# The four head masks of the context move from VectorE to GpSimd

### What is the reference?

```python
def _L0_xattn_ref(q, k, v):          # q: (32, 64, 256), k = v = ctx: (32, 64, 64)
    QH, KVH = (32, 8)
    D, G = E // QH, QH // KVH        # D = 8, G = 4
    qh = q.reshape(b, s, KVH, G, D).transpose(0, 2, 3, 1, 4)
    kh = k.reshape(b, s, KVH, D).transpose(0, 2, 1, 3)
    vh = v.reshape(b, s, KVH, D).transpose(0, 2, 1, 3)
    scores = jnp.einsum('bkgsd,bktd->bkgst', qh, kh) * (1.0 / jnp.sqrt(jnp.float32(D)))
    attn = jax.nn.softmax(scores, axis=-1)
    out = jnp.einsum('bkgst,bktd->bkgsd', attn, vh)

x = _layernorm(x + _L0_attn_ref(x, ...))
x = _layernorm(x + _L0_xattn_ref(x, ctx_512, ctx_512))
x = _layernorm(x + _L0_ffn_ref(x, ...))
```

### Which lines change?

The function that makes the four masked copies is taken out of VectorE's list and put into GpSimd's, in each case right behind the subtraction of the same tile. The operation, its operands and its semaphore waits are the same; no other list changes.

```diff
-            def spread_context(t):                       # in VectorE's block
-                dve.wait_ge(c_ready, at(t, c_ready, 1))
-                if t > 1:
-                    dve.wait_ge(eB_ps, at(t - 1, eB_ps, 0))
-                for h in range(4):
-                    last = V.tensor_scalar(cs[:, t % 2, :, :, h], c_part[:].rearrange("p (c b t) -> p c b t", c=2, b=2),
-                                           cst[:, C_MASKB + h:C_MASKB + h + 1], None, ALU.mult)
-                last.then_inc(cs_ready, 1)
...
                 if t1 is not None:
                     mean_variance(t1, stA, bnA, varA_ready)
-                    spread_context(t1)
...
+            def spread_context(t):                       # in GpSimd's block
+                pool.wait_ge(c_ready, at(t, c_ready, 1))
+                if t > 1:
+                    pool.wait_ge(eB_ps, at(t - 1, eB_ps, 0))
+                for h in range(4):
+                    last = G.tensor_scalar(cs[:, t % 2, :, :, h], c_part[:].rearrange("p (c b t) -> p c b t", c=2, b=2),
+                                           cst[:, C_MASKB + h:C_MASKB + h + 1], None, ALU.mult)
+                last.then_inc(cs_ready, 1)
...
                     add_rope(t1)
                 if t2 is not None:
                     context_parts(t2)
+                    spread_context(t2)
                 if t4 is not None:
                     square_scores(t4)
                 if t1 is not None:
                     qk_low(t1)
```

More of the change, by code:

```diff
@@ L777, in _ @@
             largest_w13(3)
-            spread_context(0)
             largest_of_all()
@@ L799, in _ @@
             rope_part(2, 1)
-            spread_context(1)
             att_out_scale(1)
@@ L844, in _ @@
             gated(0, 2)
-            spread_context(2)
             h_low(0, 0)
@@ L1498, in _ @@
             context_parts(0)
+            spread_context(0)
             add_rope(1)
@@ L1503, in _ @@
             context_parts(1)
+            spread_context(1)
             add_rope(2)
@@ L1507, in _ @@
             context_parts(2)
+            spread_context(2)
             x1_low(1)
@@ L1546, in _ @@
             context_parts(15)
+            spread_context(15)
             rstd(15, varA_ready, stA, epsA, powA, rstdA_ready)
```

### Where does the old version spend its time?

One profiled execution on the slowest core, in us unless ns is written; L12 is line 12 of the kernel. 1 busy time (PEld: TensorE's weight loads), 2 busy tenths in 40 slices (PEclk: granted clock), 3 DMA queues, 4 the chain that ended last, 5 costly groups with the idle time before them and its releaser, 6 DMA issues.

```text
span 388.8 us, 14086 instructions
## 1 busy us (share of the span) xinstructions
PE 363.7 (94%) x5401; PEld 291.3 (75%) x5417; DVE 335.4 (86%) x1016; ACT 292.3 (75%) x702; POOL 166.3 (43%) x347
## 2 busy tenths in 40 slices
PE   8678777999999999999999999999999999999993
PEld 7666565777777878787878788777778787877752
DVE  7999988788888899898989898988898998977673
ACT  3347976779797979787888979797979788775551
POOL 2435075444535354436354544545354445241112
PEclk9999998899999999999999999999999999999998
DMA  8993000000000000000000000000000000000000
GB/s 288 323 391 132 3 2 2 5 2 3 2 16 3 16 3 15 3 16 3 15 3 2 17 2 16 4 16 2 16 3 17 3 15 3 17 3 16 0 16 28
DMA packets 7299, 13.98 MB, mean 36 GB/s; under 512 B 896, under 2 KB 5760, under 8 KB 6720
## 3 DMA queue, kind: packets, MB, share of 16 engines
q1 hardware_dynamic: 7232, 13.08, 9.6%
HBM read 10.98 MB, written 2.10 MB: 34 GB/s over the span
## 4 chain that ended last, share of the span: by engine, by line
PE 79%; DVE 4%; ACT 2%; issue 2%; POOL 1%; POOLq 0%; DVEq 0%; ACTq 0%
PE UP L1804 25%; PE ACC L1825 13%; PE PB L1774 8%; PE TR L1812 4%; PE PB L1742 4%; PE PB L1759 4%; PE PB L1761 4%; PE PA L1701 3%; PE PA L1672 2%; PE PB L1729 2%; PE PA L1690 2%; PE PA L1653 2%; PE PA L1688 1%; PE PA L1660 1%; PE PA L1631 1%
## 5 line engine op out<-in xcount | busy, mean ns | idle before, releaser
L1825 PE MATMUL ACC<-w2h,hTh 128*128 128x256 f32 x144 | 49.1, 341 | 0.2 <-DVE hTl L722 0.2
L1474 POOL TENSOR_TENSOR rope<-rope_c,rope_s 128x256 f32<-128x256 f32 x16 | 11.8, 737 | 86.8 <-DVE rope_s L552 86.8
L1804 PE MATMUL UP<-w13h,xTh 128*128 128x512 f16 (+1 forms) x160 | 45.1, 364 | 0.7 <-DVE hh L707 0.4
L1163 ACT ACTIVATE probsB<-PB,b_scale 128x512 f32<-128x512 f32 x64 | 43.5, 709 | 2.2 <-PE PB L1761 1.8
L1804 PE MATMUL UP<-w13h,xTl 128*128 128x512 f16 (+1 forms) x160 | 45.0, 363 | 0.0
L1804 PE MATMUL UP<-w13l,xTh 128*128 128x512 f16 (+1 forms) x160 | 44.8, 362 | 0.0
L1208 ACT ACTIVATE th<-UP,gate_s 128x128 f32<-128x128 f32 x128 | 39.0, 377 | 6.5 <-PE UP L1804 6.5
L631 DVE TENSOR_REDUCE mB<-PB 128x8 f32<-128x512 f32 x64 | 43.1, 686 | 0.2 <-PE PB L1742 0.2
L1219 ACT CAST hTh<-TR 128x256 fp32r<-128x256 f32 (+1 forms) x80 | 28.8, 360 | 18.6 <-PE TR L1812 17.3
L1825 PE MATMUL ACC<-w2h,hTl 128*128 128x256 f32 x144 | 40.6, 282 | 0.0
L1825 PE MATMUL ACC<-w2l,hTh 128*128 128x256 f32 x144 | 40.6, 282 | 0.0
(11 more groups left out here) (182 smaller groups left out, 1055.3 us busy)
## 6 DMA issues: line engine op xcount, KB each, us to landing
w<-w SPq DMA_DIRECT2D x4, 512.0 KB, 10.9
out<-y SPq DMA_DIRECT2D x16, 128.0 KB, 1.7
x_all<-x SPq DMA_DIRECT2D x1, 1792.0 KB, 9.7
cT<-ctx_t SPq DMA_DIRECT2D x1, 1536.0 KB, 9.9
vB<-ctx_v SPq DMA_DIRECT2D x1, 1152.0 KB, 12.2
w2f<-w SPq DMA_DIRECT2D x1, 1024.0 KB, 12.6
c_all<-ctx SPq DMA_DIRECT2D x1, 512.0 KB, 5.3
cT<-ctx_t SPq DMA_DIRECT2D x1, 512.0 KB, 11.7
```

The source lines that it names most:

```text
L1163: S.activation(probsB[:, 4 * k:4 * k + 4].rearrange("p h t -> p (h t)"), PB[k % 2][:], ACT.Exp, scale=b_scale[:, t:t + 1]).then_inc(probsB ...
L1804: last = T.matmul(UP[m % 2][:, 0:w_], a[:, t % 2, k], (w13h, w13l)[w][:, k, first:first + w_], start=(n == 0), stop=(n == 5))
L1825: last = T.matmul(ACC[:, 0:HID], a[:, m % 2, e * P:(e + 1) * P], w[:, ex], start=(m == 0 and n == 0), stop=(m == NB - 1 and e == 1 and n = ...
```

### How long did it take before?

| | |
|---|---|
| median of 3 runs | 390.49 us (388.62 to 391.59) |
| the profiled execution | 390.59 us, its span 388.8 us |
| TensorE matmuls busy | 363.7 us (94% of the span) |
| VectorE busy | 335.4 us (86%) |
| ScalarE busy | 292.3 us (75%) |
| GpSimd busy | 166.3 us (43%) |
| chain that ended last, by engine | PE 79%, DVE 4%, ACT 2%, POOL 1% |

### Did it help?

Change in run time: +15.2%.

With the masks on GpSimd the kernel takes 449.09 us (448.47 to 450.71, 4 runs), the kernel before 390.19 us in the same series. The ratio is 1.152, with a 95% interval of 1.146 to 1.157. The profiled execution's span is 447.5 us against 388.8, 58.7 us more.

The account below looks back on a forecast made before the run. The prediction took TensorE as the bound, with masks on GpSimd delaying its k stack. It added 13 tiles x 1.8 us = 23 us to 390.5, giving 413.5 us; it predicted 413 us, range 398 to 427.

Parts of the forecast that it names:

- What bounds it: Steady stretch: TensorE bounds, busy 20.95 of 21.00 us, so the 0.84 us per tile VectorE loses buys almost nothing.
- The wait and its place: At the k stack: masks ahead of the low part of q and k must fit in about 1.5 us of room.
- The length of the masks: On GpSimd: four masks take 1.9 to 3.5 us, leaning to the long form, about 3.2 us.
- The price of about 422 us for the slowest masks: Whole kernel: about 422 us if a mask takes 0.87 us and there is a ripple on ScalarE.
- The ripple on ScalarE: Behind the low part: reciprocal root, ScalarE's normalisation and the copy of the stacked q slip, adding about 0.1 us.
- The gate square and what hangs on it: Behind the masks on GpSimd: the square the second expert block waits for slips, but later demands have more room.
- TensorE then waits some 1.7 us a tile: At the k stack, tiles 3 to 15: TensorE has no slack to win the wait back; 13 x 1.8 = 23 us.
- The start: First tiles: loses or gains a microsecond or so; GpSimd delays x1's low part of tile 1, VectorE is freed.
- Slower, by how much: Whole kernel: slower by over 1% with chance 0.93, from 390.5 to 413 us, 23 us more.

### Why was the prediction wrong, though it named the right wait?

The main cause of the 449 us is where the four masks stand in GpSimd's list. They delay the low part of q and k, so TensorE, which had no idle time to give, stands still for 2.1 us in each turn, and its clock then falls to 1.2 GHz in most turns. Keeping all four masks on GpSimd but running them ahead of the rotary sum, where GpSimd idles anyway, gave 396.1 us. Of the 58.7 us by which the profiled span grew, 24.8 are the waits of eleven turns at full clock, 23.4 the lower clock in these turns, 6.0 the start and 4.5 the end, which holds a twelfth such wait.

- *What bounds it.* The forecast took TensorE as the bound and VectorE's relief (0.84 us per tile) as worth nothing in the steady part. That held: VectorE does 11.3 us less and nothing of it appears in the turns.
- *The wait and its place.* It named the k stack as the place where TensorE would wait, with 1.5 us of room ahead of it. TensorE's wait for GpSimd's low part is there, 2.08 us. The room comes out at 3.76 us (from the end of the subtraction, 173.59, to the end of the masks, 177.35) less 2.08, about 1.7 us. With two masks instead of four in front the wait was 0.34 us and the room 1.96 (158.73 to 160.69) less 0.34, about 1.6 us: it is fixed, and 1.5 was near it.
- *The length of the masks.* It took about 3.2 us for four, between bounds of 1.9 and 3.5 us from two forms of the same size. One mask took 0.932 us, four 3.7 us, outside the upper bound. So the wait was put at 1.7 us and was 2.1, and the loss per turn was put at 1.8 and was 2.25 us at full clock (22.99 less 20.74). Over the eleven steady turns that is 24.8 us. The term was mis-sized by a quarter. The sum counted thirteen turns of it, the tiles 3 to 15, but the k stack of tile 3 did not wait, so that there were twelve. With the measured term alone, 390.5 + 12 x 2.25 = 417.5 us, the time would have stayed inside the range. The price of about 422 us for the slowest masks does not follow from its own terms: 13 x (3.5 - 1.5 + 0.1) gives 418.
- *The ripple on ScalarE.* The prediction put it at 0.1 us a turn; what a turn at full clock lost beyond the wait is 2.25 - 2.08, about 0.2 us. The gate square and what hangs on it was judged harmless: with the square moved ahead of the masks TensorE's wait stayed at 2.1 us and the kernel took 451.5 us in a single run, so it was.
- *The step that failed: "TensorE then waits some 1.7 us a tile", and nothing more.* The sum priced an idle stretch of TensorE at its own length. After the 2.1 us of idling the granted clock fell to 0.50 in nine of eleven turns, for some 3.4 us in three of them and some 6.8 us in six, which made turns of 24.6 to 26.2 us out of 23.0. Over the eleven turns this is 276.3 - 228.1 - 24.8 = 23.4 us, nearly as much as the waits themselves. Filling the wait with dummy matmuls kept the clock at 1.00 and gave 426.1 us. The profile before held a hint: apart from the last microseconds, its granted clock dips only behind the one part where TensorE idled in stretches of over 1 us (1.8 us before 57.1, 1.3 us before 64.2), to 0.74 between 60 and 70 us.
- *The start.* It was put at a microsecond either way and lost 6.0 us. Two waits are new or longer, 2.6 us for x1's low part of tile 1 and 2.5 us (0.8 before) at the k stack of tile 1, but all of TensorE's idle time up to the k stack of tile 3 grew by only 1.7 us. The other 4.3 us are the same matmuls taking longer, at a mean clock of 0.88 against 0.96 (0.61 against 0.74 between 60 and 70 us). The prediction named the first of the two waits and gave it no price of its own, and it left out the clock here too.
- *Slower, by how much.* The direction was right with 0.93, the size wrong: 23 us forecast, 58.9 measured.

The Trainium skill, in "GPSIMD Engine Reference", section "Performance versus the Vector engine", gives a best case of about 1.8 cycles per element at 1.2 GHz, for a tight loop without data-dependent branching; by this figure an estimate for 256 elements is 384 ns. GpSimd's rescaling of a tile from f32 to f32 is a quarter above it (482 ns); the mask with f16 in and out, at 932 ns, is far off, and here the measurement decides.

### What carries over to other kernels?

Price work on an engine that is 43% busy by what stands behind it in that engine's list: the same four masks cost 59 us ahead of an operation that the busiest engine waits for, and nothing measurable per turn in a stretch where the engine was idle. When a change makes a TensorE without slack wait, count twice: the wait, and the time that may follow at half the clock (here 2.1 us, and then nothing, 1.6 or 3.1 us). A large new wait on a page need not be the one that sets the pace; look for the wait of the engine that was never idle before.

### What did the runs show of the hardware that was not expected?

- An idle stretch of 2.08 us in an otherwise full TensorE brought the granted clock down to 0.50 in nine of eleven turns, and not in the other two, though the stretch and the work around it were the same. The waits of about 0.3 us a turn in the kernel with two masks on each engine never did. Why two turns escaped is left open.
- GpSimd's tensor-scalar of 128x256 elements took 482 ns from f32 to f32 with two operations, 870 ns from f32 to bf16 with one, and 932 ns from f16 to f16 with a per-partition factor; VectorE made the last in about 0.28 us. Which of type, factor and written pattern makes it slow was not separated.
- With the masks on GpSimd ahead of the rotary sum, at 13.29 us of GpSimd work a turn, the turn was as long as before (20.75 against 20.73 us). Yet VectorE was not undisturbed: two small operations of 128x32 elements, which now fell beside GpSimd's subtraction and masks, took 0.50 and 0.32 us instead of 0.14 and 0.18. With the masks behind the rotary sum they took 0.15 and 0.18 us. Others beside the masks, a product of 128x256 elements among them (0.41 us against 0.42), were not longer. What sets the two apart was not separated.
